# Attention with two heads in 64-row halves of the array, the position bias as matmul rows, and single-bank row maxima

### What is the reference?

```python
def _L0_attn_ref(x, Wqkv, bqkv, Wout, bout):      # x: (8, 512, 256), 16 heads of 16
    qkv = (x @ Wqkv + bqkv).reshape(B, L, 3, n_heads, head_dim)
    q, k, v = (qkv[:, :, 0], qkv[:, :, 1], qkv[:, :, 2])
    scores = jnp.einsum('bqhd,bkhd->bhqk', q, k) / math.sqrt(head_dim)
    bias = -jnp.abs(pos[None, :] - pos[:, None]).astype(jnp.float32)
    scores = scores + slopes[None, :, None, None] * bias[None, None]
    probs = jax.nn.softmax(scores, axis=-1)
    out = jnp.einsum('bhqk,bkhd->bqhd', probs, v).reshape(B, L, D)
    return out @ Wout + bout
```

### What does the change do?

A quad's heads are put on the two 64-row halves of the array, e = 0 and 1, two heads (jj) in each. The score stack has 64 rows a head: 12 rows of bias, one of the maximum, and three products of 16 at row 16. Scores of the two halves alternate. The matmul for the maxima has its own stacks (qm, km) of 32 bias rows, with the bias to within a block of 32 keys, and 16 rows of the high parts of q and k; VectorE then takes a plain maximum with its sign turned. Each half has one PSUM bank for its maxima. Exponentials are of 1024 columns. The bias rows of km and the diagonal tables are built by VectorE at the start from small arrays, in place of loading the tables. The bias of the q and k projections is added by ScalarE; the copies to the high parts go from ScalarE to GpSimd.

```diff
-        for row, src, w in ((0, qkhi, 0), (1, qkhi, 0), (2, qklo, 0), (0, qkhi, 1), (1, qklo, 1), (2, qkhi, 1)):
-            dst = (qs, ks)[w][HD * row:HD * row + HD, hs, :]
-            sp.dma_start(dst.bitcast(F32), src[r:r + 64, 2 * g + w, :].bitcast(F32)).then_inc(stack_in[q], 16)
+        def max_stack_loads(b, q, first):
...
+            for e in range(2):
+                from_source(qm, e, SUB, q, qkhi, 0).then_inc(mstack_in[q], 16)
+                from_source(km, e, SUB, q, qkhi, 1).then_inc(mstack_in[q], 16)
+        def stack_loads(b, q, first):
...
+            for e in range(2):
+                for row, src, w in ((0, qkhi, 0), (1, qklo, 0), (2, qkhi, 0), (0, qkhi, 1), (1, qkhi, 1), (2, qklo, 1)):
+                    from_source((qs, ks)[w], e, RB + HD * row, q, src, w).then_inc(stack_in[q], 16)
+        def mrow_load(q, t):
+            sp.wait_ge(free["mt"], t + 1)
+            for e in range(2):
+                sp.dma_start(qs[side(e) + MROW:side(e) + MROW + 1, 2 * q:2 * q + 2, :].bitcast(F32),
+                             mneg[8 * e:8 * e + 8, q % 2, :].bitcast(F32)).then_inc(mrow_in[q], 16)
...
         def row(b, last):
-            mrow_load(sp, 1, NQ * b + 1)
+            for q in range(1, NQ):
+                mrow_load(q, NQ * b + q)
+                if not last:
+                    max_stack_loads(b + 1, q - 1, False)
+                    stack_loads(b + 1, q - 1, False)
...
+        def split(b, w, first):          # GpSimd
...
+            pool.tensor_copy(qkhi[:, w, :], q32[:, w % 2, :]).then_inc(hi_done, 1)
             pool.wait_ge(hi_done, n + 1)
-            pool.tensor_tensor(qklo[:, w, :], q32[:, w % 2, :], qkhi[:, w, :], ALU.subtract).then_inc(lo_done, 1)
+            pool.tensor_tensor(qklo[:, w, :], q32[:, w % 2, :], qkhi[:, w, :].bitcast(F32), ALU.subtract).then_inc(lo_done, 1)
...
         def scores(b, q, u, first):      # TensorE
-            for f in range(2):
-                bank = ps_sc[:, ring_bank(q, 2 * u + f), :].rearrange("p (s c) -> p s c", s=2)
-                wait_ring(pe, exp_done, b, q, 2 * u + f, first)
-                for s in range(2):
-                    h = QUAD * q + 2 * pr + s
-                    m = pe.matmul(bank[:, s, :], ks[0:SROWS, h, P * kt:P * kt + P], qs[0:SROWS, h, HALF * f:HALF * f + HALF],
-                                  start=s == 0, stop=f != kt // 2, skip_group_check=True)
-                if f == kt // 2:
-                    h = QUAD * q + 2 * pr
-                    for part in range(2):
-                        m = pe.matmul(bank[:, :, P * (kt % 2):P * (kt % 2) + P], ident_r[:, :], near[:, part, h:h + 2, :],
-                                      start=False, stop=part == 1, skip_group_check=True)
-                m.then_inc(scores_done, 1)
+            if not (first and q == 0 and u < 2):
+                pe.wait_ge(exp_done, unit(b, q, u) - 1)
+            bank = [ps_sc[:, 2 * f + e, :].rearrange("p (j c) -> p j c", j=2) for e in range(2)]
+            on_diagonal = f == kt // 2
+            for jj in range(2):
+                for e in range(2):
+                    m = pe.matmul(bank[e][:, jj, :], ks[side(e):side(e) + 64, 2 * q + jj, P * kt:P * kt + P],
+                                  qs[side(e):side(e) + 64, 2 * q + jj, HALF * f:HALF * f + HALF],
+                                  start=jj == 0, stop=not on_diagonal, skip_group_check=True)
+            if on_diagonal:
+                cols = slice(P * (kt % 2), P * (kt % 2) + P)
+                for half in range(2):
+                    for e in range(2):
+                        pe.matmul(bank[e][:, :, cols], pick_half[side(e):side(e) + 64, half, :],
+                                  near_hi[side(e):side(e) + 64, q, kt // 2, half, :, :],
+                                  start=False, stop=False, skip_group_check=True)
+                for half in range(2):
+                    for e in range(2):
+                        m = pe.matmul(bank[e][:, 1, cols], pick_half[side(e):side(e) + 64, half, :],
+                                      near_lo[side(e):side(e) + 64, q, kt // 2, half, :],
+                                      start=False, stop=half == 1, skip_group_check=True)
+            m.then_inc(scores_done, 1)
-        def maxima(b, q, i, first):
+        def maxima(b, q, i, e, first):
...
-            wait_ring(pe, mx_done, b, q, i, first)
+            if not (first and q == 0 and i == 0):
+                pe.wait_ge(mx_done, 2 * unit(b, q, i) + e - 1)
-            pe.matmul(ps_mx[:, ring_bank(q, i), :], qs[0:PAD, h, P * qt:P * qt + P], ks[0:PAD, h, :],
-                      start=True, stop=True).then_inc(mx_ready, 1)
+            pe.matmul(ps_mx[:, e, :], qm[side(e):side(e) + SUB + HD, 2 * q + jj, P * qt:P * qt + P],
+                      km[side(e):side(e) + SUB + HD, 2 * q + jj, :], start=True, stop=True).then_inc(mx_ready, 1)
...
+                    maxima(..., u, 0, False)     # in row(): before scores(b, q, u, first)
                     scores(b, q, u, first)
+                    maxima(..., u, 1, False)     # behind it; then the value matmuls and the jobs
...
-                    for f in range(2):           # ScalarE
-                        act.activation(probs[:, u, L * f:L * f + L], ps_sc[:, ring_bank(q, 2 * u + f), :],
-                                       ACT.Exp).then_inc(exp_done, 1)
+                    act.activation(probs[:, kt, f, :], ps_sc[:, 2 * f:2 * f + 2, :].rearrange("p a b -> p (a b)"),
+                                   ACT.Exp).then_inc(exp_done, 1)
...
         def row_max(b, q, i, first):     # VectorE
-            dve.tensor_tensor_reduce(biased[:, i % 2, :], ps_mx[:, ring_bank(q, i), :], table[:, h, off:off + L], 1.0, -3.0e38,
-                                     ALU.add, ALU.max, mx[:, q % 2, i:i + 1]).then_inc(mx_done, 1)
+            for e in range(2):
+                dve.wait_ge(mx_ready, 2 * unit(b, q, i) + e + 1)
+                c = 8 * e + KT * jj + qt
+                dve.tensor_reduce(mx[:, q % 2, c:c + 1], ps_mx[:, e, :], AX.X, ALU.max, negate=True).then_inc(mx_done, 1)
...
+        for h in range(2 * NQ):          # VectorE, once, at the start
+            m = dve.tensor_scalar(km[:, h, :], mrows[:, 1, :], slope[:, h:h + 1], None, ALU.mult)
+        dve.tensor_copy(qm[:, :, :], mrows[:, 0:1, :].to_broadcast((P, 2 * NQ, L))).then_inc(mrows_done, 1)
...
+        for q in range(NQ):
+            for jj in range(2):
+                m = dve.tensor_scalar(near_stage[:, q, jj], near_base[:, :, :, :], slope[:, 2 * q + jj:2 * q + jj + 1], None, ALU.mult)
```

More of the change, by code:

```diff
@@ L36 @@
 VW = 32
[L37 to L43, removed]
+MROW = 12
+RB = 16
+UNITS = 2 * KT
+SUB = 32
 JOBS = {
@@ L73, in attention_phase @@
     bqk = sb("bqk", [P, 4], F32)
+    bqs = sb("bqs", [P, 4], F32)
     bv = sb("bv", [P, D], F32)
@@ L109, in attention_phase @@
     lo_done = sem("lo_done")
+    mstack_in = [sem(f"mstack_in{q}") for q in range(NQ)]
     stack_in = [sem(f"stack_in{q}") for q in range(NQ)]
@@ L138, in job_index, with unit @@
         return t - 1
[L140 to L153, removed]
+    def unit(b, q, u):
+        return UNITS * (NQ * b + q) + u
     def jobs(qd, u, first, last):
@@ L214, in _ @@
-        sp.wait_ge(cleared, 3)
-        for q in range(NQ):
-            stack_loads(sp, 0, q, True)
-        sp.wait_ge(full["xt"], 2)
-        x_load(sp, 1)
-        mrow_load(sp, 0, 0)
-        def row(b, last):
-            mrow_load(sp, 1, NQ * b + 1)
-            if not last:
[L224 to L232, removed]
+        sp.dma_start(pick_stage, a["pick_half"]).then_inc(near_in, 16)
@@ new lines, in _ @@
+        sp.dma_start(near_base[:, :, :, :], a["near_base"]).then_inc(near_in, 16)
+        sp.wait_ge(mrows_done, 2)
+        for q in range(2):
+            max_stack_loads(0, q, True)
+        for q in range(2):
+            stack_loads(0, q, True)
+        sp.wait_ge(full["xt"], 2)
+        x_load(1)
+        for q in range(2, NQ):
+            max_stack_loads(0, q, True)
+            stack_loads(0, q, True)
+        sp.wait_ge(rows_in, 64)
+        mrow_load(0, 0)
+        def row(b, last):
+            for q in range(1, NQ):
[3 more added lines that the diff above has]
+                    stack_loads(b + 1, q - 1, False)
+            if not last:
+                mrow_load(0, NQ * b + 4)
+                max_stack_loads(b + 1, 3, False)
+                stack_loads(b + 1, 3, False)
@@ L243, in _ @@
     def _(pool):
[L244 to L248, removed]
         pool.memset(zeros[:, :, :], 0.0).then_inc(cleared, 1)
+        for e in range(2):
+            pool.dma_start(ks[side(e):side(e) + RB, :, :], a["k_rows"][e]).then_inc(rows_in, 16)
+            pool.dma_start(qs[side(e):side(e) + RB, :, :], a["q_rows"][e]).then_inc(rows_in, 16)
         def x_low(b):
@@ L271, in clear_slots @@
                            zeros[:, :, :].to_broadcast((P, n, D))).then_inc(zero_done, 16)
[L273 to L277, removed]
+        x_low(0)
```

(131 more changed lines are left out.)

184 lines of the change are left out of this document (86 added, 98 removed).

### What did one profiled run look like?

The page is one execution under the profiler, slowest core; times in us unless marked ns, Lnnn a source line. Parts: engine busy times, 40 slices in busy tenths (PEclk is TensorE's granted clock), DMA queues, the critical chain, the costliest instruction groups (busy, mean ns, idle before and its releaser), DMA issues. The chain is left out here.

```text
span 1474.5 us, 25893 instructions
## 1 busy us (share of the span) xinstructions
PE 1307.2 (89%) x7220; PEld 943.8 (64%) x7221; DVE 808.9 (55%) x2427; ACT 593.6 (40%) x1153; POOL 284.1 (19%) x239
## 2 busy tenths in 40 slices
PE   4499999999999999955999999868499999999885
PEld 3266666666666666635888888646366666666553
DVE  4467676767666667506777778554222222222477
ACT  1055555555555555622333322222133333333353
POOL 4010101010102020014111111017720000000375
PEclk9589999999999999977999999979899999999998
DMA  9814443434343433147111100037411212121364
GB/s 222 107 23 76 73 83 65 88 65 87 66 86 66 90 61 76 48 133 288 44 61 55 43 14 15 15 112 258 140 53 61 65 60 68 60 68 60 95 183 139
DMA packets 81455, 127.95 MB, mean 87 GB/s; under 512 B 10718, under 2 KB 59598, under 8 KB 80606
## 3 DMA queue, kind: packets, MB, share of 16 engines
q1 hardware_dynamic: 70656, 84.18, 25.6%
q0 software_dynamic: 10752, 43.20, 9.4%
HBM read 62.06 MB, written 39.85 MB: 69 GB/s over the span
## 5 line engine op out<-in xcount | busy, mean ns | idle before, releaser
L513 DVE CUSTOM_DVE_ANT_0 biased<-ps_mx,table 128x512 f16<-128x512 f32 x512 | 337.9, 687 | 194.5 <-PE ps_mx L359 192.1
L450 ACT ACTIVATE probs<-ps_sc 128x512 f32<-128x512 f32 x512 | 279.0, 601 | 277.2 <-PE ps_sc L349 168.9
L359 PE MATMUL ps_mx<-ks,qs 96*128 96x512 f32 x512 | 209.6, 447 | 26.2 <-DMA ks<-qkhi 24.2
L1501 PE MATMUL ps_up<-expert_w,xT 128*128 (+1 forms) x416 | 200.3, 604 | 13.8 <-ACT xT L1557 13.8
L1517 PE MATMUL ps_y<-expert_w,hT 128*128 (+1 forms) x832 | 202.3, 387 | 3.3 <-ACT hT L1569 3.3
L344 PE MATMUL ps_sc<-qs,ks 113*128 113x256 f32 x1024 | 187.4, 285 | 0.0
L344 PEld LDWEIGHTS ps_sc<-qs,ks 113*128 113x128 f32 x1024 | 167.4, 191 | 20.7 <-ACT probs L450 4.6
L1517 PEld LDWEIGHTS ps_y<-expert_w,hT 128*128 128x128 f32 x832 | 153.8, 195 | 21.6 <-ACT hT L1569 3.8
L1653 DVE TENSOR_TENSOR pre<-ps_up,b 128x512 f32<-128x512 f32 x104 | 71.9, 691 | 148.8 <-PE ps_up L1501 146.3
L359 PEld LDWEIGHTS ps_mx<-ks,qs 96*128 96x128 f32 x512 | 95.8, 197 | 88.1 <-DVE mx L513 58.5
L330 PE MATMUL ps_o<-probs,v 128*32 128x512 f32 x1024 | 136.2, 604 | 2.2 <-ACT oT L435 1.1
(11 more groups left out here) (219 smaller groups left out, 1808.4 us busy)
## 6 DMA issues: line engine op xcount, KB each, us to landing
slots_scratch<-zeros POOLq DMA_DIRECT2D x8, 1152.0 KB, 5.6
xrow<-slots_scratch SPq DMA_DIRECT2D x72, 128.0 KB, 2.1
routed_scratch<-yrow SPq DMA_DIRECT2D x72, 128.0 KB, 1.7
qs<-qkhi SPq DMA_DIRECT2D x64, 128.0 KB, 3.8
ks<-qkhi SPq DMA_DIRECT2D x64, 128.0 KB, 5.3
expert_w<-in_rw_dram POOLq DMA_DIRECT2D x2, 4096.0 KB, 18.9
xin<-in_x_dram SPq DMA_DIRECT2D x8, 512.0 KB, 5.5
qs<-qklo SPq DMA_DIRECT2D x32, 128.0 KB, 4.2
```

The lines of the kernel that those rows point to most:

```text
L359: pe.matmul(ps_mx[:, ring_bank(q, i), :], qs[0:PAD, h, P * qt:P * qt + P], ks[0:PAD, h, :], start=True, stop=True).then_inc(mx_ready, 1)
L450: act.activation(probs[:, u, L * f:L * f + L], ps_sc[:, ring_bank(q, 2 * u + f), :], ACT.Exp).then_inc(exp_done, 1)
L513: dve.tensor_tensor_reduce(biased[:, i % 2, :], ps_mx[:, ring_bank(q, i), :], table[:, h, off:off + L], 1.0, -3.0e38, ALU.add, ALU.max, mx ...
L1501: m = pe.matmul(ps_up[:, par, :], xT[:, k, :], w1[:, e, k, :], start=k == 0, stop=k == KC - 1)
```

### How fast was the old version?

| | before |
|---|---|
| time, median of 3 runs | 1480.09 us (1472.74 to 1480.1) |
| profiled execution: its span | 1474.5 us |
| TensorE matmul busy | 1307.2 us (89%) |
| TensorE weight load busy | 943.8 us (64%) |
| VectorE busy | 808.9 us (55%) |
| ScalarE busy | 593.6 us (40%) |
| GpSimd busy | 284.1 us (19%) |
| row maxima, VectorE, 512 times | 337.9 us, 687 ns each |
| exponentials, ScalarE, 512 times | 279.0 us, 601 ns each |
| matmuls of the row maxima, 512 times | 209.6 us |
| matmuls of the scores, 1024 times | 187.4 us |
| matmuls of the diagonal bias, 512 times | 103.6 us |

### What did the forecast say?

TensorE was taken to bound the attention stage: 105 us saved there, about a third lost, leaves 70, plus 14 at the start makes 84 us, so 1480 becomes 1396 us, with a range of 1345 to 1440.

### Faster or slower?

The edit cost 0.6% of the run time.

| | before | after |
|---|---|---|
| time, median of 5 runs | 1478.59 us (1472.74 to 1480.1) | 1486.47 us (1483.27 to 1488.1) |
| ratio, 95% interval | | 1.006 (1.0039 to 1.0081) |
| profiled execution: its span | 1474.5 us | 1484.6 us |
| TensorE matmul busy | 1307.2 us | 1271.6 us |
| VectorE busy | 808.9 us | 799.3 us |

The forecast was 1396 us and faster; the kernel became 0.6% slower. The first quad of a row carries most of the jobs, the last the fewest.

A forecast was written before the change was run, and what follows sets the result against it.

The forecast's parts named there:

- 14 us won at the start: Start: with the tables gone, the first row maximum comes near 44 us in place of 57.5, 14 us more saved.
- TensorE sets the pace of the kernel before: Attention stage: VectorE waits 59.1 us of 180 ahead of its row maxima, 58.4 of it for TensorE.
- The halves run at the same time: Score matmuls on the two 64-row halves overlap, 0.47 to 0.24 us a unit; otherwise 1494 us (chance of slower 0.11).
- A unit falls from 1.18 to 0.77 us: TensorE's unit in attention: scores 0.24, diagonal bias 0.18, maxima 0.35 us on average; 0.41 less, 105 us over 256 units.
- About a third of it is lost to VectorE and SyncE: Attention: of 105 us saved, 70 remain, as maxima wait for VectorE with one bank a half and transfers may delay scores.
- SyncE's transfers: SyncE's queue: 18 transfers a quad in place of 7, at 0.60 us each 10.8 us, which may delay scores.
- The exponentials stay off the path: Attention: the exponentials, and the copies moved between ScalarE and GpSimd, were claimed to stay off the path.

### Why was the prediction wrong?

The forecast was 1396 us from 1480: 105 us of TensorE's work saved, a third of it lost, and 14 us won at the start. Measured were 1486 against 1479, 0.6% slower. The main cause: TensorE's work did fall, by an estimated 2.9 of 14.9 us in the last quad of a row, and all of it came back as waits, about 2.0 us between TensorE and VectorE, which hand over through one PSUM bank a half of the array, and 0.9 us for ScalarE. And the load of the next input row, stuck behind more transfers on SyncE's queue, made the kernel slower on top of that.

(A row is one of the batch; it has four quads, and a quad eight units. The value matmuls, the weights times v, stand in every second unit. The last quad carries the fewest jobs and is the plainest to read.)

- **"TensorE sets the pace of the kernel before": right.** With VectorE's maxima cut to 128 of 512 keys there, the last quad of a row kept its 14.9 us and the time fell by 0.8% only. VectorE's idle gaps were the right thing to read. What was left unread is how little slack it had where TensorE is quick: in a unit without value matmuls TensorE needed 1.19 us and VectorE's two maxima 1.22, and VectorE caught up only in the next unit, of 2.38 us. The plain maximum of the new kernel is no faster than the one with the bias added (685 against 687 ns).
- **"The halves run at the same time": right.** With the matmuls of one half put behind those of the other, on top of an earlier input load, the kernel took 1528 us in place of 1462, and a quad about 2 us more. The Trainium skill ("TensorE: Matmul & The Clock Gate", Part 3: Packing small matmuls — row/col tiling) states that matmuls in different row groups run concurrently, and that weight loads overlap with running matmuls only when the row group differs. These two runs agree with the first. The trace of the kernel before does not show the second: there a weight load of 113 rows runs from 349.53 to 349.72 us, while a matmul of 113 rows is running (349.52 to 349.81). What part of the gain from alternating is owed to the weight loads was not separated.
- **"A unit falls from 1.18 to 0.77 us": too much, but the sum came near.** In the kernel with an earlier input load, value matmuls spread over both units and maxima over 128 keys, a unit takes 0.67 us off the diagonal and 1.13 on it, 0.90 on average. Forecast were 0.59 and 0.95, by halving the columns of every pair; both kinds of units take more than that, the one on the diagonal with its eight short bias matmuls most. Luck made up for it: a unit with value matmuls was 1.19 us longer than one without before (2.37 against 1.18) and is 1.00 longer after (2.13 against 1.13), which the forecast had not counted. By these steps TensorE's own work in the last quad of the new kernel is about 12.0 us, 2.9 less than the 14.9 before; were it the same in all 32 quads, that is some 90 us, against the 105 forecast (an estimate; no run has this kernel without its waits).
- **"About a third of it is lost to VectorE and SyncE": the step that failed. All of it was lost.** The quad of 14.9 us stayed 14.9. The wait had been named, one bank a half in place of a ring of three, and its size was guessed and not worked out. The forecast's own figures, with the 1.19 us that value matmuls added before, give a larger loss: a unit without value matmuls goes at VectorE's 1.22 us, one with them at 0.77 + 1.19 = 1.96, a pair at 3.18 in place of 3.55, so that 47 us of 105 remain and not 70. In the new kernel a unit without value matmuls and off the diagonal, with 0.67 us of work, took 1.28 and 1.48 us, waiting for VectorE, whose two maxima take 1.28. Where TensorE is away for a microsecond at the value matmuls, VectorE empties both banks and idles, for 1.13 us in one such place, and has no other maxima to take up. VectorE's maxima fill 105 of 180 us, so it is not full: the two engines work in turn. Spreading the value matmuls over both kinds of units, with no work taken from any engine, brought the last quad from 14.9 to 13.3 us; cutting the maxima to 128 keys brought it to 13.7; both, to 13.0. A second bank a half was not tried.
- **SyncE's transfers: the right place, the wrong victim.** The scores did not wait for their stacks in the steady loop. The next input row did hold TensorE: its load is issued behind the last quad's stack loads, now twelve and four in place of six, and TensorE's weight load waits 2.1 to 2.7 us for it in the first quad; in three of the six middle rows a stretch of 7 us at 1.2 GHz, the lower level, followed, and a shorter one in a fourth. With that load moved a few quads ahead, the first quad fell from 23.8 to 20.7 us, the half-clock stretches in the loop went, and the kernel took 1462.5 us, 1.2% faster than before. Of the 24 us between the two kernels 19 lie in the attention loop, and it is this wait that turned the change from a small gain into a small loss.
- **"14 us won at the start": 1.3.** The first maxima came at 45.1 us, as forecast (44). Then two of them took 1.56 us with one bank a half, against 1.22 before (TensorE stood at half clock there in both), and the first row of maxima, ready at 62.3 us, was issued at 73.3 behind stack loads for quads that were not due. The first scores started at 75.9 us, before at 77.2.
- **"The exponentials stay off the path": wrong, by 0.9 us in the last quad.** The value matmuls of a quad's fourth unit (unit 3) wait for ScalarE's copy of the output of the quad before, which stands behind an exponential of 1024 columns. With TensorE quicker and the exponential longer, the unit took 2.57 us where its work is 1.67 (0.67 and 1.00). It kept 2.57 us when VectorE's maxima were cut, and fell to 2.15 when half of each exponential was left out as well. In the kernel before, leaving out half took 0.1 us a quad.
- **Open.** With maxima over 128 keys a quad still took 13.7 us, against 13.0 with the value matmuls spread as well. Some of that is ScalarE's copy; that the rest is the round trip from matmul to maximum to the next matmul is argued, not shown. The stages behind attention, which the change does not touch, took 6.9 us more in the profiled execution after (845.3 us against 838.4 from the last score matmul to the end, at a granted clock of 0.93 against 0.94), and 837.3 with the earlier input load; why the clock fell differently there was not tried. That is more than the 4.5 us by which the attention loop itself grew.

### What carries over to other kernels?

When an engine that sets the pace is made faster, work out the next engine's time for the same unit before the gain is summed: here 1.19 us stood against 1.22. And ask how far each of them can run ahead: with one buffer between two engines and uneven work on one side, their times add where they should overlap; spreading the long piece evenly gave back 1.6 of 14.9 us without any work taken away. Follow the chain on the third engine too: a longer instruction there delays whatever stands behind it. Count the transfers in front of a load that someone waits for, on the queue where it stands: a load that needs nothing from the loop belongs far ahead.

### What did the runs show of the hardware?

- A matmul with 64 rows of contraction in one half of the array overlaps with one in the other half when they alternate: a unit of two maxima, four score and eight bias matmuls took 1.13 us alternating and 1.70 with one half behind the other.
- VectorE's maximum of 512 columns from PSUM costs 685 ns, and 290 ns for 128 columns: a quarter of the columns costs 42% of the time.
- Six waits of TensorE's matmuls for the input row, of 1.15 to 1.79 us in an otherwise full loop, ended differently: after those of 1.54, 1.63 and 1.79 us 6.8 us at 1.2 GHz followed, after the one of 1.15 us 3.4 us, and after those of 1.46 and 1.64 the clock stayed at the upper level. The length of the wait alone did not decide it.
- A weight load ran beside a matmul on the same rows: 349.53 to 349.72 us beside a matmul of 349.52 to 349.81, both of 113 rows, in the kernel before.
